# A five-stage transformer kernel on eight cores: stages without a common stop, and the MLP's rows turned by DMA

**Profiler page.** How to read it: one execution, slowest core, us unless ns; L and a number is a source line. 1 busy time by engine, 2 the same in 40 slices (tenths; PEclk the granted TensorE clock), 3 DMA queues, 4 the chain that set the end, 5 groups by cost and what they waited for, 6 DMA issues and landing times.

```text
span 3575.1 us, 46815 instructions; the slowest of 8 cores (3540.7 to 3575.1 us)
## 1 busy us (share of the span) xinstructions
PE 3155.7 (88%) x18442; PEld 1513.6 (42%) x18442; DVE 1520.5 (43%) x2715; ACT 863.2 (24%) x1324; POOL 1092.9 (31%) x988
## 2 busy tenths in 40 slices
PE   5877886778965999999999968888499999999999
PEld 2433442334423444444444533444244444444446
DVE  2556654768852222322232227888332223222222
ACT  1111111546641111111111115666211111111111
POOL 4355546434411122212212115444021222212212
PEclk9989897889987999999999989999699999999999
DMA  9766659777766343343423245767642221212202
GB/s 186 149 158 177 167 156 173 110 158 164 182 171 217 80 103 92 84 100 91 100 73 78 71 111 110 153 158 184 195 174 77 74 86 65 77 70 78 83 30 83
DMA packets 343597, 433.53 MB, mean 121 GB/s; under 512 B 208850, under 2 KB 243922, under 8 KB 342354
## 3 DMA queue, kind: packets, MB, share of 16 engines
q1 hardware_dynamic: 291138, 327.23, 32.6%
q0 software_dynamic: 38736, 70.27, 12.9%
q10 hardware_dynamic: 13504, 33.03, 2.8%
HBM read 303.30 MB, written 173.02 MB: 133 GB/s over the span
## 4 chain that ended last, share of the span: by engine, by line
PE 73%; DVE 10%; DMA 4%; SPq 3%; ACT 3%; issue 3%; ACTq 2%; POOL 2%; POOLq 0%; DVEq 0%
PE m_pu L1483 35%; PE m_pd L1498 18%; PE a_pr L1157 5%; PE p_qp L786 4%; PE p_yp L840 3%; DVE a_pT L1279 2%; PE a_pr L1223 2%; PE a_av L1206 1%; ACTq L1590 1%; ACT a_pT L1348 1%; DMA wA<-WkT 1%; PE p_yp L770 1%; DVE p_den L895 1%; PE a_sc L1179 1%; DVE a_nr L1268 1%
## 5 line engine op out<-in xcount | busy, mean ns | idle before, releaser
L1483 PE MATMUL m_pu<-wA,m_w1b 128*128 128x512 bf16 (+3 forms) x4752 | 978.6, 367 | 0.0
L1483 PEld LDWEIGHTS m_pu<-wA,m_w1b 128*128 128x128 bf16 x4752 | 463.3, 98 | 495.3
L1603 ACT ACTIVATE wA<-m_pu,m_b1c 128x512 bf16<-128x512 f32 (+3 forms) x378 | 250.7, 664 | 1612.3 <-PE m_pu L1483 1612.2
L1157 PE MATMUL a_pr<-wA,a_xT 128*128 128x512 bf16 x1744 | 446.5, 399 | 74.2 <-DMA a_xT<-xlb 30.2
L1498 PE MATMUL m_pd<-m_w,m_h 128*128 128x512 bf16 x2208 | 506.0, 379 | 0.0
L1557 DVE SCALAR_TENSOR_TENSOR m_h<-m_pu,m_b1c,wA 128x512 bf16<-128x512 f32 (+3 forms) x288 | 207.7, 721 | 653.5 <-ACT wA L1603 653.4
L1348 ACT ACTIVATE a_pT<-a_sc,a_nb 128x1024 bf16<-128x1024 f32 (+1 forms) x344 | 362.1, 1102 | 167.7 <-PE a_sc L1179 166.6
L1498 PEld LDWEIGHTS m_pd<-m_w,m_h 128*128 128x128 bf16 x2208 | 213.6, 98 | 246.3
L1620 POOL TENSOR_TENSOR m_rs<-m_rs,mhalf 128x1 f32<-128x1 f32 x69 | 39.4, 571 | 907.2 <-DVE m_rs L1539 907.2
L1483 PE MATMUL m_pu<-wA,w1a 128*128 128x512 bf16 (+3 forms) x1440 | 302.3, 372 | 8.7 <-DVE m_h L1557 7.0
L1279 DVE TENSOR_TENSOR a_pT<-a_pT,a_mul 128x256 bf16<-128x256 bf16 (+1 forms) x476 | 251.8, 566 | 112.2 <-ACT a_pT L1348 111.9
(11 more groups left out here) (115 smaller groups left out, 2908.7 us busy)
## 6 DMA issues: line engine op xcount, KB each, us to landing
xfsp<-p_xf SPq DMA_DIRECT2D x39, 512.0 KB, 3.0
a_xr<-xfsp SPq DMA_DIRECT2D x35, 512.0 KB, 5.2
xasp<-a_xr SPq DMA_DIRECT2D x35, 512.0 KB, 3.7
m_xr<-xasp SPq DMA_DIRECT2D x35, 512.0 KB, 5.7
xlsp<-m_xr SPq DMA_DIRECT2D x35, 512.0 KB, 3.4
a_xr<-xlsp SPq DMA_DIRECT2D x35, 512.0 KB, 5.3
xbsp<-a_xr SPq DMA_DIRECT2D x35, 512.0 KB, 3.7
m_xa<-xasp SPq DMA_DIRECT2D x34, 512.0 KB, 5.5
```

The lines of the kernel that those rows point to most:

```text
L1157: m = e.matmul(Z[:, :], T[:, kc * 128:(kc + 1) * 128], A.wqkv[:, kc * 1536 + s * 512:kc * 1536 + s * 512 + 512], start=kc == 0, stop=kc == 7)
L1483: m = e.matmul(M.PU[at][:, lo:w], M.w1_cols(kc, pr * 256 + part * 128), M.hT[gi % 2][:, kc * 512 + lo:kc * 512 + w], start=kc == 0, stop=k ...
L1603: e.activation(ge[:, lo:w], M.PU[at + 1][:, lo:w], AF.Gelu, bias=M.b1c[:, 2 * pr + 1:2 * pr + 2])._wait_ge(*K.t_up(li, gi, pr, 1)).then_in ...
```

**Starting point.**

| what | value |
| --- | --- |
| times of the kernel before | 3582.03, 3740.11, 3581.82 us |
| profiled execution: its own time, its span | 3576.64 us, 3575.1 us |
| spans of the eight cores | 3540.7 to 3575.1 us |
| granted TensorE clock, mean of a core | 0.946 to 0.953 |
| busy TensorE, VectorE, ScalarE, GpSimd | 88%, 43%, 24%, 31% |
| chain that ended last: PE, DVE, DMA, issue, ACT's queue | 73%, 10%, 4%, 3%, 2% |

**Task.**

```python
x = x + block_attention(layernorm(x), W_qkv, W_out, b_out)   # causal within blocks of 128, one head of 1024
y = layernorm(x)
for l in range(2):                                           # 2 x 8192 rows of 1024
    h = shift_token(y)                                       # second half of the columns from the row before
    q, k, v = split(h @ wqkv[l])                             # 1024 x 1536, 8 heads of 64
    q, k = rotary(l2norm(q) * qs[l], l2norm(k) * ks[l])
    y = y + local_attention(q, k, v) @ wo[l]                 # window 512
    h = shift_token(y)
    h = (h - mean(h)) / sqrt(var(h) + 1e-5) * ln_g[l] + ln_b[l]
    a, g = split(h @ w1[l] + b1[l])                          # 1024 x 5460
    y = y + (a * gelu(g)) @ w2[l] + b2[l]                    # 2730 x 1024
x = x + y
```

**Patch.** The common wait (`left`) is gone: an engine enters the next stage when its own instructions are done, and single waits guard what the stages share. The memory maps are laid out anew so that buffers needed early lie over buffers that are free early. Work at the head of a stage is put into the tail of the one before: loads of the first blocks (`ahead`), fetch, norm and turn of the MLP's first group, and the loads of w1, w2 and of layer 1's attention weights, which are now cut in pieces of 128 rows and issued by GpSimd. In the MLP one transposing DMA for each block (`flip`) takes the place of the eight TensorE transposes, and VectorE applies scale and bias to the turned bf16 rows in place in SBUF. The plan's first three hunks are of block attention and of attention; the rest stands in the order of the file.

```diff
             add("score", g)
+            if g == NG - 1:
+                add("ahead")
...
+                if j == NB:
+                    seq += [one("consts"), one("fetch", 0, 0), one("fetch", 0, 1)]
+                if g == NG - 1:
+                    seq += [one("row", 0, i), one("flip", 0, i), one("fetch", *mlp_rows[i + 2])]
+                    seq += [one("w1", 1, kc) for kc in (2 * i, 2 * i + 1)]
...
-        for j in range(b_lo, b_lo + 2):
-            add("xload", j)
-        if li > 0:
-            add("wa")
-        for j in range(b_lo + 2, b_lo + 4):
-            add("xload", j)
-        add("x", b_lo)
+        if li == 1:
+            add("x", b_lo)
...
+        for kc in range(8):
+            add("w1", 2, kc)
         for i in range(len(groups[last])):
-            for _ in out_p(last, i):
-                pass
+            for c in range(3 * i, min(3 * i + 3, 8)):
+                add("turn", 0, c)
+            for nh in range(2):
+                add("p", last, i, nh, nh)
             add("st", last, i)
...
+        def weights():
+            for kc in range(8):
+                add("w1", 3, kc)
+                yield 1
+            for kc in range(NCH):
+                add("w2", kc)
+                yield 1
+
         def prep(gi):
-            if gi > 0:
-                yield 300
+            yield 300
             for i in range(len(groups[gi])):
                 add("row", gi, i)
                 yield 600
+                add("flip", gi, i)
                 if 4 * gi + i + 2 < len(rows):
                     add("fetch", *rows[4 * gi + i + 2])
+            yield 400
             for c in range(8):
                 add("turn", gi, c)
-                yield 250
+                yield 200
...
+                if li == 0 and pr == 21 and gi == len(groups) - 1:
+                    add("ahead")
+                    for kc in range(8):
+                        add("wa", kc)
...
-        add("fetch", *rows[0])
-        add("fetch", *rows[1])
-        side = prep(0)
-        next(side)
-        next(side)
-        add("weights")
-        for _ in side:
-            pass
         for gi in range(len(groups)):
             side = prep(gi + 1) if gi + 1 < len(groups) else iter(())
-            weave(paced(both(gi), pieces if gi > 0 else iter(()), 7), 43 + len(groups[gi]) * 6, side, 4400.0)
+            main = paced(both(gi), pieces, 7) if gi > 0 else paced(both(gi), weights(), 1)
+            weave(main, 43 + len(groups[gi]) * 6, side, 4400.0)
...
-        self.wqkv, self.wo = k.wA[:, 0:12288], k.wA[:, 12288:16384]
...
+        if li == 0:
+            self.wqkv, self.wo = k.wA[:, 0:12288], k.wA[:, 12288:16384]
+            self.xT = [sb(pfx + f"xT{i}", [128, D], BF16) for i in range(8)]
+        else:
+            self.wqkv = sb(pfx + "wqkv", [128, 12288], BF16)
+            self.xT = [k.wA[:, i * D:(i + 1) * D] for i in range(8)]
...
-    e.drain().then_inc(*K.left.up("block", "sync"))
+        elif name == "ahead":
+            e.wait_ge(*K.t_q(NG - 1, 7))
+            e.wait_ge(*K.sg[3]("xf"))
+            for j in range(4):
+                sync_xload(K, e, 0, 0, j)
+            e.wait_ge(*K.t_s(NG - 1))
+            e.dma_start(out=K.A[0].qsk[:], in_=K.qsk_in[0]).then_inc(*K.c[2].up("qsk", 0, by=16))
+            for j in range(4):
+                sync_table(K, e, 0, 0, j)
...
     groups = attn_groups(b_lo)
-    pr_free = [None] * 3
+    if li == 0:
+        pr_free = [K.v_y(NB - 1, 0), K.v_y(NB - 1, 1), None]
+    else:
+        pr_free = [K.v_d(0, NB - 1, 0), K.v_d(0, NB - 1, 1), None]
     sc_free = [None] * 2
     av_free = None
-    e.wait_ge(K.left.sem, 5 * (1 + 2 * li))
-    e.wait_ge(*K.wa[0](li))
+    e.wait_ge(*(K.wa[2](1, 7) if li else K.wa[0](0)))
...
+def load_w1(K, e, li, part, kc):
+
+    M = K.M[li]
+    lo, w = W1CUT[part] * 256, w1_width(part)
+    if kc == 0:
+        e.wait_ge(*narrow_end(K, "w1", li, part))
+        if part == 1:
+            e.wait_ge(*K.t_z("v", li, NB - 1))
+        if part == 2:
+            e.wait_ge(*K.t_sc(li, NG - 1, 3))
+        if part == 3:
+            e.wait_ge(*K.t_av(li, NG - 1, 3, 1))
+    e.dma_start(out=M.w1[part][:, kc * w:(kc + 1) * w], in_=K.sw1[li][kc * 128:(kc + 1) * 128, lo:lo + w]).then_inc(
+        *K.w[part].up("w1", li, kc, by=16))
...
+def sync_flip(K, e, li, b_lo, gi, i):
+    M = K.M[li]
+    if i == 0 and gi >= 2:
+        e.wait_ge(*K.t_up(li, gi - 2, 21, 0))
+    e.wait_ge(*K.g_row("h", li, gi * 4 + i))
+    e.dma_start_transpose(out=sap(M.hT[gi % 2], i * 128, [[512, 8], [1, 128]]), in_=M.hb[i]).then_inc(
+        *K.hb[i].up(li, gi, by=16))
...
+        elif name == "ahead":
+            e.wait_ge(*K.t_up(0, len(groups) - 1, 21, 0))
+            e.wait_ge(*K.sg[3]("m"))
+            for j in range(4, 8):
+                sync_xload(K, e, 1, 4, j)
+            e.wait_ge(*K.v_g(0, len(groups) - 1, 21))
+            e.dma_start(out=K.A[1].qsk[:], in_=K.qsk_in[1]).then_inc(*K.c[2].up("qsk", 1, by=16))
+            for j in range(4, 8):
+                sync_table(K, e, 1, 4, j)
+            e.dma_start(out=K.A[1].mul[:], in_=K.mul_in).then_inc(*K.c[0].up("mul", 1, by=16))
...
-        if name == "turn":
-            gi, c = a
-            tb = M.TB[c % 2]
-            if c == 0 and tb_free[0]:
-                e.wait_ge(*tb_free[0])
-            for i in range(len(groups[gi])):
-                m = e.transpose(tb[:, i * 128:(i + 1) * 128], M.hb[i][:, c * 128:(c + 1) * 128], K.ident[:])
-                if c == 0:
-                    m._wait_ge(*K.g_row("h", li, gi * 4 + i))
-                elif i == 0 and tb_free[c % 2]:
-                    m._wait_ge(*tb_free[c % 2])
-            m.then_inc(*K.t_x.up("h", li, gi, c))
-            tb_free[c % 2] = K.v_h(li, gi, c)
-        elif name == "up":
...
+def vector_turn(K, e, li, b_lo, gi, c):
+    M = K.M[li]
+    n = len(mlp_groups(b_lo)[gi])
+    if gi == 0 and c == 0:
+        e.wait_ge(*K.c[0]("gc", li))
+        e.wait_ge(*K.c[1]("lnb", li))
+    if c == 0:
+        for i in range(n):
+            e.wait_ge(*K.hb[i](li, gi))
+    o = M.hT[gi % 2][:, c * 512:c * 512 + n * 128]
+    e.tensor_scalar(o, o, M.gcl[:, c:c + 1], M.lnb[:, c:c + 1], ALU.mult, ALU.add).then_inc(*K.v_h.up(li, gi, c))
...
-        if name == "weights":
-            e.wait_ge(*K.ld[1]("xa", li, 1))
-            w1v = M.w1b[:].rearrange("p (g n) -> p g n", g=8)
-            for k in range(1, 4):
-                lo, hi = W1CUT[k] * 256, min(W1CUT[k + 1] * 256, W1C)
-                e.wait_ge(*narrow_end(K, "w1", li, k))
-                e.dma_start(out=w1v[:, :, lo - 1280:hi - 1280],
-                            in_=K.sw1[li][:, lo:hi].rearrange("(g p) n -> p g n", p=128)).then_inc(
-                    *K.w[k].up("w1", li, by=16))
-            for k in range(2):
-                e.wait_ge(*narrow_end(K, "w2", li, k))
-                e.dma_start(out=M.w2[:].rearrange("p (g n) -> p g n", g=NCH)[:, k * 11:(k + 1) * 11, :],
-                            in_=K.sw2[li][k * 1408:(k + 1) * 1408, :].rearrange("(g p) n -> p g n", p=128)).then_inc(
-                    *K.w[4 + k].up("w2", li, by=16))
-            e.wait_ge(*K.c[2]("b1c", li))
...
+        elif name == "w2":
+            kc = a[0]
+            if kc == 0:
+                for j in range(NB - 4, NB):
+                    e.wait_ge(*K.st[j % 4]("o", li, j))
+            if kc in (0, 11):
+                e.wait_ge(*narrow_end(K, "w2", li, kc // 11))
+            e.dma_start(out=M.w2[:, kc * 1024:(kc + 1) * 1024], in_=K.sw2[li][kc * 128:(kc + 1) * 128, :]).then_inc(
+                *K.w[4 + kc // 11].up("w2", li, kc, by=16))
+        elif name == "wa":
+            kc = a[0]
+            if kc == 0:
+                e.wait_ge(*narrow_end(K, "qkv", 1, 0))
+                e.wait_ge(*K.v_g(0, len(groups) - 1, 21))
+            e.dma_start(out=K.A[1].wqkv[:, kc * 1536:(kc + 1) * 1536],
+                        in_=K.sqkv[1][kc * 128:(kc + 1) * 128, :]).then_inc(*K.wa[2].up(1, kc, by=16))
```

More of the change, by code:

```diff
@@ L205, in plan_attn @@
         ga = 1
-        ring = [0]
+        ring = [1]
         back = [iter(())]
+        mlp_rows = [(gi, i) for gi, gr in enumerate(mlp_groups(OWN_B if li else 4)) for i in range(len(gr))]
         whole = set()
@@ L241, in slot @@
                 yield from one("n", j - 1)
-            if j + 1 < NB:
+            if j + 1 < NB and (li == 1 or j >= 2):
                 yield from one("x", j + 1)
@@ L467, in __init__ @@
-        self.qT = [sb(pfx + f"qT{i}", [128, 4 * 512], BF16) for i in range(2)]
-        self.vw = [sb(pfx + f"vw{i}", [128, 4 * 8 * 66], BF16) for i in range(4)]
[L469 to L473, removed]
+        self.qsk = sb(pfx + "qsk", [128, 256])
@@ new lines, in __init__ @@
+        self.sq = [sb(pfx + f"sq{i}", [128, D]) for i in range(2)]
+        if li == 0:
+            self.t1 = [sb(pfx + f"t1{i}", [128, D]) for i in range(2)]
+            self.t2 = [sb(pfx + f"t2{i}", [128, D]) for i in range(2)]
+        else:
```

(146 more changed lines are left out.)

218 lines of the change are left out of this document (82 added, 136 removed).

**Predicted.** TensorE was taken to bound the MLP stages; drains, first loads and weight loads the boundaries. Gains of 129, 15 and 28 us, 172 in sum, less 30 lost, led to 3438 us, range 3405 to 3490.

**After the run.** Change in run time: -2.9%.

The kernel went from 3582.95 us (median of four runs, 3581.82 to 3740.11) to 3477.99 us (3467.80 to 3580.60): the ratio is 0.9708, 95% interval 0.9691 to 0.9724, or about 105 us.

The account below looks back on a forecast made before the run.

Parts of the forecast that it names:

- what comes back: Norms, turns and waits for first rows or tables at four boundaries cost 5 to 10 us each, 30 in all.
- The MLP's transposes, moved from TensorE to DMA: In each MLP group, dropping 32 TensorE transposes saves about 1.8 us; sixteen later groups give 28 us.
- the turning DMA and the scaling in place would hide: In the MLP, turned rows have a whole group's 114 us to arrive, so DMA transposes and in-place scaling hide.
- w2 late: In each MLP GpSimd issues 38 weight pieces; w2, needed only after 74 us of up products, should be in time.
- The gaps at the boundaries: Four boundary stretches of 20, 62, 31 and 49 us: 129 us idle, plus 15 us for transposes and clock.
- The strongest way to the other side: GpSimd's queue: weight loads and turning DMAs stall last attention, first MLP group about 90 us a layer; time 3600 us.

**Why the prediction was right, and which of its steps were wrong.**

The time, 3477.99 us, lies in the range of 3405 to 3490 us and the direction was right; the predicted 3438 us was 40 us too low (its own sum, 172 us gained less 30 lost, gives 3440). The reason for the gain was named rightly, the size of what comes back was not.

**Main cause of the measured outcome.** TensorE stood idle at the entries of the stages, and the change closes these gaps by doing in the tail of one stage what the head of the next has to wait for. In the trace of before, attention's first products waited 26.9 and 30.2 us and the transposes at the two MLP entries 76.3 us for GpSimd's norms. After attention's last product the MLP of layer 0 ended 1036.9 us later, now 981.5, in layer 1 1010.6 and now 954.4. With the first rows and the loads of w1 put back behind attention, and no stop, the kernel took 3512.50 and 3524.99 us (38 us more by the ratios, with a wide interval of 0.9723 to 0.9905) and TensorE waited 88.6 us at the two entries. The rows do this, not w1: with the rows alone put back it took 3514.48 us (a single time) with 65.7 us of such waits, with the loads of w1 alone 3458.67 us, not more than the changed kernel. With the common stops alone put back it took 3498.40 and 3498.80 us, 20 us more (the intervals overlap): a stop cost TensorE 19.4 us at the first boundary, 11.2 at the third and 1.6 at each MLP entry. With the MLP's turns back on TensorE it took 3499.33 us, 21 us more. In the kernel with the stops attention's first product of layer 0 still came at 563.9 us, not 573.6, and the wait at the third boundary was 11.2 us, not 30.2; so the loads moved ahead of attention give some 29 us there, though they weren't tried alone. The parts, 79 and 29 us against 105, need not add up, as they share waits.

**The MLP's transposes, moved from TensorE to DMA: right.** 1.8 us a group of four blocks were forecast from the spacing of groups, and the spacing went from 114.02 to 112.24 us. Sixteen groups were taken as full, though the last of each layer has three and two blocks: 1.78 x (14 + 5/4) = 27.1 us instead of 28. That TensorE's busy time for the 32 transposes, 3.1 us, would overstate them was right. The Trainium skill, page TensorE: Matmul & The Clock Gate, section Part 4: PE-mode transpose, has such a transpose as a MATMUL with an identity as one operand; the trace agrees, listing the 32 as matmuls of `m_tb<-ident`. That the turning DMA and the scaling in place would hide was right too: TensorE doesn't wait for them in the MLP. Nor was w2 late. (The 38 weight pieces named for each MLP are those of layer 0; layer 1 has 30, without the eight of the next attention.)

**The gaps at the boundaries: about right in sum, wrong in one place.** The forecast read the stretch from 620 to 640 us as the first boundary, 13 us idle. The first boundary is elsewhere: attention's first product of layer 0 is at 573.6 us, and the gap is the 26.9 us before it. The stretch that was read is a wait inside attention for the first turned q blocks. The gross gain, from the measured stages, is 27.1 + 30.1 at the two attention entries; 55.4 + 14.2 - 13.8 = 55.8 and 56.2 - 13.4 = 42.8 at the MLP entries (the new stall put back, the turns taken out); and 27.1 for the turns: 182.9 us, against 172 forecast. The 11 us between them are in the main the first boundary, 27.1 against 13; for the two MLP entries together 100 us were forecast and 98.6 came, for the third boundary 30 and 30.1.

**What comes back: the step that failed.** The forecast allowed 5 to 10 us at each of four boundaries, 30 in all, for four row norms on a chain that goes through VectorE and for first products that wait for their rows or tables. It had no term for what the moved loads do to the short transfers of the stage that they are moved into. Measured are 49.7 us in attention of layer 0, 23.1 in layer 1 and 14.2 in the last MLP group of layer 0, 87.0 us in all; 182.9 - 87.0 = 95.9, the difference of the spans but for rounding. Three things make up 78 of the 87 us; the other 9 aren't placed, and 6.0 of them may be a longer wait of the output's products for VectorE (7.3 us in all, 1.3 before):

- The last turns of the attention output, the transposing DMAs that its output product reads. TensorE's wait for them rose from 22.4 to 77.3 us, 31.9 of it in layer 0 and 23.0 in layer 1. The turn that ended the longest wait landed 28.07 us after its issue in layer 0 and 23.80 in layer 1; before, these were 2.60 and 6.62, so landing alone is 42.7 us more. With all the loads of w1 held back until attention's last product the wait fell to 41.4 us, so 35.9 of the 54.9 us come from the loads: 5120 KB were issued in 7.5 us from 1042.46 us on, when the first of the last three turns was issued at 1047.42. These turns then held SyncE's queue for 9.24, 11.40 and 3.05 us instead of 1.18 each. The deciding turns landed in 6.74 and 7.05 us with the loads held back. With the rows taken out of the last attention group as well the wait fell to 31.7. The Trainium skill, page DMA: Bandwidth & Descriptors, section Queues, rings and completion order, has each DMA engine serve its queues in turn, packet by packet, so that a transfer shares the engines with loads issued elsewhere; the trace agrees, with the last three turns of layer 0 landing in 8.2 to 28.1 us beside the loads and in 2.6 to 4.9 before the change.
- The stall of 14.2 us. In the last MLP group of layer 0 SyncE issues attention's first four turned blocks before the residual rows that the down products need. The chain of the changed kernel (start us, us, what):

```profile
2022.95 14.82 SPq L740
...
2042.21 6.42 DMA m_xr<-xasp
...
2048.77 2.34 POOL m_xr L1740
...
2051.20 0.70 DVE m_xr L1689
...
2051.95 12.64 PE m_pd L1611 x44
```

  The fourth turning DMA holds the queue for 14.82 us, and the load of the rows, issued behind it, comes late. The move ahead thus has a price in the stage that it is moved into. That the weights of attention, loaded in the same stretch (8 transfers of 384 KB, landing in 15.4 us), lengthen it may be but wasn't tried.
- The ramp of layer 0. Attention's first product is 27.1 us earlier, yet the wait for the first turned q blocks ends at 614.9 us instead of 633.2: 8.8 us are lost on the way. Before, the chain there goes through GpSimd; now it leaves GpSimd near 582 us and goes through SyncE's queue from 587.66 to 609.68 us, over turns and loads of tables. This is read from the traces, and the cause wasn't tested.

**The strongest way to the other side** was that loads on GpSimd's queue and the turning DMAs stall the last attention group by more than the stops cost, about 90 us a layer. The mechanism is the one that was found; its size was 50 us in layer 0, the ramp included, and 23 in layer 1. In the first MLP group, where stalls were feared too, the trace has no wait of TensorE.

**How sure.** That the loads of w1 stretch the turns is shown by two kernels and their waits on all eight cores: 71.9 to 79.4 us in the changed kernel, 43.6 to 53.5 with two of its three pieces held back, 38.8 to 51.7 with all three. The rest of the added wait, 19 us, goes with SyncE's queue serving the first rows: it waited 18.1 us for GpSimd's norms there even with all loads held back, and taking the rows out brought 9.7 us. But with the rows alone taken out and w1 early the wait also fell to 50.9 us, and there the loads no longer left in one burst; so the two causes aren't independent: the traces divide the wait into landing and late issue, but no clean division by cause is claimed. Holding two of the three pieces of w1 back gave 3451.71 and 3454.23 us, 24 to 26 us less but without an interval; holding all three back wasn't told apart from the changed kernel by the interval in the total (ratio 0.9656, 0.9577 to 0.9735), as the MLP of layer 0 then took 1003.4 us instead of 981.5.

**What to carry to other kernels.**

A common stop is cheap when all engines end together (1.6 us here); what costs is the chain of first loads, norms and turns behind it, so move that chain ahead first and price the stop by itself. Then ask what the moved transfers meet: a load that waits only on semaphores long up leaves as soon as its queue is free, in a burst, so give it a wait that holds it until the short, urgent transfers of the tail are through, and not much longer: held back, the weights crowd the next stage's own loads (one took 22.32 us to land here). Place a boundary by the first instruction of the next stage in the trace, not by a dip in the clock or in the busy time.

**What the runs showed of the hardware.**

- The queue that issues a turning DMA can be held by it for long beside bulk loads: 1.18 us at the end of attention before the change, 9.24, 11.40 and 14.82 us beside weight loads after it. The cost falls on everything behind it in that queue, residual rows among it.
- The 14 small loads took GpSimd 7.47 us to issue, about half a microsecond each, while SyncE's turns stood: GpSimd didn't feel the crowd that it made. That isn't so of every queue. Before the change two loads of w2, each of half of it (2816 KB), held ScalarE's queue for 12.72 and 12.34 us.
- TensorE's granted clock fell to 0.50, its lower level of 1.2 GHz, in the idle stretches, before the change (1070 to 1100 us) and after it (1050 to 1070 us). After the change 1084 to 1102 us of layer 0's MLP ran at 1.00 from the start; before, 1122 to 1140 us ran at 0.88. The slow products moved with the gap: after the change they are the output's last ones, with 0.70 from 1076 to 1080 us. Two stretches, first before, then after (from:to, length, busy us with instructions of TensorE, its weight loads, VectorE, ScalarE and GpSimd, clock, DMA share, GB/s):

```profile
1122.00:1140.00 18.00, 17.63 (x97) 10.07 (x98) 7.05 (x15) 3.05 (x6) 3.92 (x6) 0.88 0.87 313
```

```profile
1084.00:1102.00 18.00, 18.00 (x112) 10.78 (x111) 9.63 (x17) 4.06 (x7) 6.47 (x12) 1.00 0.59 192
```
